# Third-stage attention on Trainium2: finished contexts turned in a bank of the exponentials' ring, copied by ScalarE and scaled by GpSimd

## The edit

The turned context no longer takes a bank of VectorE's ring. `line_up` walks through the schedule once and gives each piece and each turn the one of banks 3 to 5 that came free first (in the last quad banks 0 to 2 belong to it too). ScalarE copies the turned half with its sums (17 of every 32 columns) to `c_raw`, in the order of the exponentials; VectorE takes the reciprocals from `c_raw`, five of its own units after the turn; GpSimd multiplies and writes `ctx`. The very last half keeps the old way, with TensorE, VectorE and a bank of its own. VectorE's ring is 49 entries a quad instead of 51. The loops over quads and the counts on semaphores follow from this. Parts left out below: three semaphores, and the same walk over the schedule in the loops of VectorE and TensorE.

```diff
@@ -1236,6 +1236,8 @@
         batches = [(0, 0), (1, 0), (0, 1), (1, 1), (0, 2), (0, 3), (1, 2), (1, 4), (1, 5), (1, 6), (1, 7), (1, 3)]
         NBATCH = len(batches)
         HALF0 = batches.index((0, 3))
+        RAW1 = 4
+        BEHIND = 5
         PIECES = NBATCH * QH
         DIAG = TILES * QH
 
@@ -1246,8 +1248,7 @@
 
         LATE = len(units(range(QH)))
         FIRST = LATE + 1 + len(units(range(1)))
-        RING = len(units(range(QH))) + 3
-        assert RING % SLOTS == 0
+        RING = len(units(range(QH))) + 1
 
         def schedule(ahead, beyond, behind=True):
 
@@ -1291,25 +1292,46 @@
 
 
         PIECE_BANKS = (3, 4, 5)
-        LAST_BANKS = PIECE_BANKS + tuple(u for u in range(SLOTS) if u != (FIRST - 1) % SLOTS)
-
-        def piece_banks(n):
-            return LAST_BANKS if n == QUADS - 1 else PIECE_BANKS
-
-        def slot_of(n, behind, k):
-
-            return (FIRST - 1) % SLOTS if n == QUADS - 1 else (FIRST - behind + k) % SLOTS
-
-        def read_before(n, used):
-
-            return used if n == QUADS - 1 else used - (SLOTS - 1)
-
-        def before_step(n, behind):
-
-            shorter = len(units(range(1))) if isinstance(n, int) and n == QUADS - 1 else 0
-            return n * RING + (FIRST - behind - shorter)
-
-
+
+        def follows(n):
+
+            return n < QUADS - 1, n < QUADS - 2, n > 0
+
+        def slot_of(n, k):
+
+            return (before_step(n) + k) % SLOTS
+
+        def before_step(n):
+
+            shorter = len(units(range(1))) if n == QUADS - 1 else 0
+            return n * RING + FIRST - shorter
+
+        TAIL = (QUADS - 1, 1)
+        line = {}
+        line_bank = []
+        line_before = []
+
+        def line_up():
+
+            used = {bank: None for bank in PIECE_BANKS}
+            for n in range(QUADS):
+                if n == QUADS - 1:
+                    used.update({(before_step(n) + u) % SLOTS: "unit" for u in range(SLOTS)})
+                for what, a in schedule(*follows(n)):
+                    key = {"piece": ("piece", n, a), "turn": ("turn", n, a), "last turn": ("turn", n - 1, a)}.get(what)
+                    if key is None:
+                        continue
+                    bank = min(used, key=lambda b: used[b] if isinstance(used[b], int) else -1)
+                    line[key] = len(line_bank)
+                    line_before.append(used[bank])
+                    used[bank] = len(line_bank)
+                    line_bank.append(bank)
+
+        line_up()
+
+        def pieces_done(n, p):
+
+            return line["piece", n, p] + 1
 
         with ExitStack() as sc_:
             qs = [quad0_q] + [sb(f"qs{u}", [P, QH, S], BF16, stack=sc_) for u in range(1, 4)]
@@ -1321,7 +1343,8 @@
             mp = sb("c_mp", [QH * TILES, 3, P], BF16, stack=sc_)
             mr = sb("c_mr", [QH * TILES, P], stack=sc_)
             ot = sb("c_ot", [P, S], stack=sc_)
-            rec = sb("c_rec", [P, 2, TILES // 2 * QH], stack=sc_)
+            rec = sb("c_rec", [P, 3, TILES // 2 * QH], stack=sc_)
+            raw = sb("c_raw", [P, 2, TILES // 2, QH, HD + 1], stack=sc_)
 
             c_ld = [sem(f"c_ld{u}") for u in range(4)]
             c_one = sem("c_one")
...
@@ -1398,12 +1424,25 @@
                                 continue
                             for h in range(QH):
                                 p = m * QH + h
-                                wait_apart(pool, c_ex, n * PIECES + (p + 1), passed_p)
+                                wait_apart(pool, c_ex, pieces_done(n, p), passed_p)
                                 blk = pt[:, p % (2 * QH), 0:P]
                                 nc.gpsimd.affine_select(out=blk, in_=blk, compare_op=ALU.is_ge, fill=0.0, base=0,
                                                         pattern=[[1, P]], channel_multiplier=-1).then_inc(c_af, 1)
                                 d += 1
+                            if m == RAW1 and n:
+                                scale(n - 1, 1)
+                        scale(n, 0)
                         assert d == DIAG
+
+                    def scale(n, half):
+
+                        pool.wait_ge(c_rec, n * 2 + half + 1)
+                        from_ = raw[:, half, :, :, :]
+                        to = ctx[:, n // 2, half * 4:half * 4 + 4, n % 2 * QH * HD:(n % 2 + 1) * QH * HD]\
+                            .rearrange("p t (h d) -> p t h d", d=HD)
+                        nc.gpsimd.tensor_tensor(to, from_[:, :, :, 0:HD],
+                                                rec[:, half, :].rearrange("p (t h o) -> p t h o", h=QH, o=1)
+                                                .broadcast_to([P, TILES // 2, QH, HD]), ALU.mult).then_inc(c_ctx, 1)
 
                     for n in range(0, QUADS):
                         mask(n, 0)
@@ -1416,22 +1455,38 @@
                         nc.scalar.activation(ot[:, half * 512:(half + 1) * 512], psum[:, 6 + half, :],
                                              ACT.Copy).then_inc(c_oe, 1)
 
-                    def step(n, last=None):
-                        for m, (half, j) in enumerate(batches):
-                            w = span(half, j)[1]
-                            for h in range(QH):
-                                p = m * QH + h
-                                act.wait_ge(c_sb, n * PIECES + (p + 1))
-                                bank = piece_banks(n)[p % len(piece_banks(n))]
-                                nc.scalar.activation(pt[:, p % (2 * QH), 0:w], psum[:, bank, 0:w], ACT.Exp, scale=SCALE3).then_inc(c_ex, 1)
-                            if m == 1 and last is not None:
-                                contexts(last, 1)
+                    def context(n, half):
+
+                        k = line["turn", n, half]
+                        act.wait_ge(c_sb, k + 1)
+                        if n:
+                            act.wait_ge(c_ctx, n * 2 + half - 1)
+                        c4 = psum[:, line_bank[k], :].rearrange("p (t h w) -> p t h w", h=QH, w=VW)
+                        nc.scalar.activation(raw[:, half, :, :, :], c4[:, :, :, 0:HD + 1],
+                                             ACT.Copy).then_inc(c_ex, 1)
+
+                    def exponentials(n, p):
+
+                        m, h = divmod(p, QH)
+                        k = line["piece", n, p]
+                        w = span(*batches[m])[1]
+                        act.wait_ge(c_sb, k + 1)
+                        nc.scalar.activation(pt[:, p % (2 * QH), 0:w], psum[:, line_bank[k], 0:w], ACT.Exp,
+                                             scale=SCALE3).then_inc(c_ex, 1)
+                        if h == QH - 1:
+                            if m == 1 and n:
+                                contexts(n - 1, 1)
                             if m == HALF0 + 2:
                                 contexts(n, 0)
 
-                    step(0)
-                    for n in range(0, QUADS - 1):
-                        step(n + 1, n)
+                    for n in range(QUADS):
+                        for what, a in schedule(*follows(n)):
+                            if what == "piece":
+                                exponentials(n, a)
+                            elif what == "turn":
+                                context(n, a)
+                            elif what == "last turn":
+                                context(n - 1, a)
                     contexts(QUADS - 1, 1)
 
                 @block.vector
@@ -1459,38 +1514,50 @@
                         ch.link(nc.vector.tensor_copy(mp[:, 1, :], mr[:, :]))
                         nc.vector.tensor_tensor(mp[:, 2, :], mr[:, :], mp[:, 1, :], ALU.subtract).then_inc(c_mp, 1)
 
-                    def context(pair, i, half, slot, used):
-
-                        dve.wait_ge(c_ap, used + 1)
-                        c4 = psum[:, slot, :].rearrange("p (t h w) -> p t h w", h=QH, w=VW)
-                        r4 = rec[:, half, :].rearrange("p (t h o) -> p t h o", h=QH, o=1)
+                    def tail_context():
+
+                        n, half = TAIL
+                        dve.wait_ge(c_tt, 1)
+                        c4 = psum[:, PIECE_BANKS[0], :].rearrange("p (t h w) -> p t h w", h=QH, w=VW)
+                        r4 = rec[:, 2, :].rearrange("p (t h o) -> p t h o", h=QH, o=1)
                         ch.link(nc.vector.reciprocal(r4, c4[:, :, :, HD:HD + 1]))
-                        o = ctx[:, bass.ds(pair, 1), half * 4:half * 4 + 4, i * QH * HD:(i + 1) * QH * HD]\
-                            .rearrange("p o t (h d) -> p (o t) h d", d=HD)
+                        o = ctx[:, n // 2, half * 4:half * 4 + 4, n % 2 * QH * HD:(n % 2 + 1) * QH * HD]\
+                            .rearrange("p t (h d) -> p t h d", d=HD)
                         nc.vector.tensor_tensor(o, c4[:, :, :, 0:HD], r4.broadcast_to([P, 4, QH, HD]),
                                                 ALU.mult).then_inc(c_ac, 1)
 
-                    def step(n, u, pair, pair_last, ahead=True, beyond=True):
```

(120 more changed lines are left out.)

## The program it belongs to

```python
def _L1_attn_ref(hidden_states, qkv_w, qkv_b, out_w, out_b):
    B, S, E, H = (2, 256, 512, 32)      # the input's S is 1024
    ...
    q = _rope(q, cos, sin)
    k = _rope(k, cos, sin)
    scores = jnp.einsum('bqhd,bkhd->bhqk', q, k) * scale
    causal = jnp.tril(jnp.ones((s, s), dtype=scores.dtype))
    scores = scores + (1.0 - causal) * MASK_VAL
    probs = jax.nn.softmax(scores, axis=-1)
    ctx = jnp.einsum('bhqk,bkhd->bqhd', probs, v).reshape(b, s, e)
    return ctx @ out_w + out_b
```

## The kernel as it stood

| | before |
| --- | --- |
| median of 3 runs | 719.31 us (719.24 to 719.43) |
| the profiled execution, its own time | 718.67 us |
| its span on the slowest core, core 3 | 716.6 us (706.3 to 716.6 over the cores) |
| busy over the span: PE, DVE, ACT, POOL | 601.8, 494.9, 284.3, 263.6 us |
| turned contexts, start of the first and of the last | 412.7 and 636.4 us of the span |

### One profiled run, no edit

The page is one execution under the profiler, slowest core; times in us unless marked ns, Lnnn a source line. Parts: engine busy times, 40 slices in busy tenths (PEclk is TensorE's granted clock), DMA queues, the critical chain, the costliest instruction groups (busy, mean ns, idle before and its releaser), DMA issues. The chain is left out here.

```text
span 716.6 us, 9983 instructions; the slowest of 8 cores (706.3 to 716.6 us)
## 1 busy us (share of the span) xinstructions
PE 601.8 (84%) x3276; PEld 361.4 (50%) x3276; DVE 494.9 (69%) x1178; ACT 284.3 (40%) x614; POOL 263.6 (37%) x379
## 2 busy tenths in 40 slices
PE   3788527999999899799468969999999999979846
PEld 2566416898989778688212323333333333235543
DVE  2499996646363777977879857888888887016854
ACT  1341121313231421222201736766667766954311
POOL 0569831114141417456370222232323233322760
PEclk9899775999998999899655989999999999999857
DMA  8501107000000201417479967254270000000000
GB/s 205 187 30 59 59 17 180 2 1 1 1 1 0 59 1 59 134 45 203 143 161 156 176 179 118 35 86 75 48 119 3 1 2 2 2 1 0 1 0 29
DMA packets 46627, 46.31 MB, mean 65 GB/s; under 512 B 8048, under 2 KB 33520, under 8 KB 46576
## 3 DMA queue, kind: packets, MB, share of 16 engines
q1 hardware_dynamic: 46576, 45.68, 28.2%
HBM read 34.46 MB, written 11.01 MB: 63 GB/s over the span
## 5 line engine op out<-in xcount | busy, mean ns | idle before, releaser
L1426 ACT ACTIVATE c_pt<-psum 128x512 f32<-128x512 f32 (+3 forms) x384 | 163.0, 495 | 102.0 <-PE psum L1546 100.7
L1403 POOL TENSOR_SCALAR_AFFINE_SELECT c_pt<-c_pt 128x128 f32<-128x128 f32 x256 | 72.1, 292 | 185.2 <-ACT c_pt L1426 180.3
L173 DVE CUSTOM_DVE_ANT_0 c_junk<-psum,mixed 128x512 bf16<-128x512 f32 (+3 forms) x240 | 110.9, 484 | 28.6 <-PE psum L164 28.3
L164 PE MATMUL psum<-ks,qs 96*128 96x512 bf16 (+3 forms) x288 | 92.5, 344 | 6.9 <-DVE row_mx L176 3.7
L176 DVE TENSOR_REDUCE row_mx<-psum 128x1 f32<-128x512 f32 x128 | 87.7, 686 | 14.1 <-PE psum L164 13.5
L1546 PE MATMUL psum<-qs,ks 99*128 99x512 bf16 (+3 forms) x288 | 82.4, 332 | 6.9 <-DMA qs<-c_mp 6.2
L1561 PE MATMUL psum<-c_pt,vs 128*32 128x512 f32 (+3 forms) x768 | 82.5, 502 | 2.8 <-ACT c_pt L1426 2.0
L1546 PEld LDWEIGHTS psum<-qs,ks 99*128 99x128 bf16 x288 | 26.4, 98 | 64.9 <-ACT c_pt L1426 40.8
L943 POOL TENSOR_TENSOR b_room<-b_room 128x256 f32<-128x256 f32 x32 | 21.3, 669 | 100.3 <-ACT b_room L1007 100.3
L164 PEld LDWEIGHTS psum<-ks,qs 96*128 96x128 bf16 x288 | 28.3, 99 | 46.9 <-DVE row_mx L173 19.1
L446 POOL TENSOR_TENSOR a_prod<-a_qkv 128x2048 f32<-128x2048 f32 x8 | 39.2, 4897 | 34.7 <-DVE a_qkv L350 33.2
(11 more groups left out here) (227 smaller groups left out, 1238.2 us busy)
## 6 DMA issues: line engine op xcount, KB each, us to landing
ks<-k_scr SPq DMA_DIRECT2D x36, 128.0 KB, 4.5
qs<-q_scr SPq DMA_DIRECT2D x36, 128.0 KB, 7.0
v_scr<-b_v SPq DMA_DIRECT2D x8, 512.0 KB, 3.1
vs<-v_scr SPq DMA_DIRECT2D x8, 512.0 KB, 9.0
stage<-in_w SPq DMA_DIRECT2D x6, 512.0 KB, 10.9
stage<-in_up SPq DMA_DIRECT2D x4, 512.0 KB, 13.9
stage<-in_down SPq DMA_DIRECT2D x4, 512.0 KB, 3.4
q_scr<-b_room SPq DMA_DIRECT2D x6, 256.0 KB, 2.9
```

The source lines that it names most:

```text
L164: return nc.tensor.matmul(psum_part[:, 0:hi - lo], q[0:KR, h, i * P:(i + 1) * P], k[0:KR, h, lo:hi], start=True, stop=True)
L173: return nc.vector.tensor_tensor_reduce(out=junk[:, 0:w], in0=psum_part[:, 0:w], in1=causal[:, 512 - w:512], scale=1.0, scalar=-3.4e38, op ...
L1403: nc.gpsimd.affine_select(out=blk, in_=blk, compare_op=ALU.is_ge, fill=0.0, base=0, pattern=[[1, P]], channel_multiplier=-1).then_inc(c_af, 1)
L1426: nc.scalar.activation(pt[:, p % (2 * QH), 0:w], psum[:, bank, 0:w], ACT.Exp, scale=SCALE3).then_inc(c_ex, 1)
```

## Measured

Change in run time: -0.65%.

| | before | changed |
| --- | --- | --- |
| first comparison | 719.37 us | ratio 0.9935 (0.991 to 0.996), 714.9 us as the mean of the two executions compared |
| second comparison, in a later round | 719.9 us (mean of 10) | ratio 0.9972 (0.9928 to 1.0016), 718.1 us (mean of 7) |
| all compared executions, mean | 719.4 us (37) | 717.3 us (9) |
| mean of the eight cores' spans in them | 711.6 us | 708.8 us |
| stretch of the attention (below) | 187.36 us, 187.0 to 187.9 | 185.68 us, 185.4 to 186.1 |

The account below looks back on a forecast made before the run. It took TensorE, VectorE and ScalarE, coupled through two rings of three PSUM banks, to set the pace together. A gain of 4.5 us on VectorE less 2.3 us charged for ScalarE gave -2.2 us: 717.1 us, range 713.0 to 720.7.

Parts of the forecast that it names:

- neither ring rules alone: Attention: TensorE, VectorE and ScalarE are coupled through two rings of three PSUM banks, and neither ring alone sets the pace.
- the step that let the weight loads' waits tell more than the matmul records: TensorE: matmul records (33.7 of 35 us) start while the one before runs; weight loads' waits in 210 us tell more.
- two thirds of the removed waits or of the freed time come back: VectorE's ring: about 4.5 us gained, as VectorE, losing a 424 ns product per context, is the busier partner.
- its bounds: VectorE's side: at most 7.8 us from waits of 0.56 us per context, or 5.9 us of freed VectorE time.
- ScalarE's copies and the turns in its ring cost 2.3 us: Exponentials' ring: fifteen copies, 5.7 us, and a bank filled by four transposes; much fits ScalarE's 30% idle, 2.3 us charged.
- GpSimd's product is free: GpSimd gets fifteen products of about 670 ns each, on an engine that mostly waits; nothing charged.
- The last quad: Exponentials get a sixth bank there, worth some tenths of a us, which the two extra copies use up.
- The strongest way to the other side: Exponentials' ring pays 14 x 0.38 plus about 0.2 us a turn, VectorE's time lost waiting: about 721.5 us; slower: 0.19.

## Review

### Why the prediction was right, and where its sizes were wrong

The prediction was 717.1 us, 2.2 us faster, from a gain of 4.5 us on VectorE's side less 2.3 us on ScalarE's. The kernel did get faster: the ratio to before was 0.9935 (0.991 to 0.996) in the first comparison and 0.9972 (0.9928 to 1.0016) in the second, and over all compared executions the means are 719.4 and 717.3 us. Below, *the stretch* is the time on each core from ScalarE's copy of the second quad's first finished half to its last such copy, as the median of the eight cores.

**The main cause is the product that VectorE no longer does.** It takes 0.42 us per turned context. With the product alone put back on VectorE, and the bank, ScalarE's copy and the late reciprocal left as changed, the attention's stretch of seven quads went back from 185.68 us to 187.65 us, and to within 0.1 us of that on all eight cores; before the change it was 187.36 us. With the product made twice in the kernel before, it rose to 189.16 us. So eleven products under maxima, 4.6 to 5.2 us of VectorE's time, are worth 1.8 to 2.0 us.

**That neither ring rules alone: right.** Before the change, TensorE's weight loads waited 44.7 us for exponentials and 33.1 us for maxima in 210 us of attention. A microsecond of VectorE's products costs 0.38 to 0.39 us of time, one of ScalarE's copies some 0.15 us. But the step that let the weight loads' waits tell more than the matmul records was wrong. A load can wait while the matmuls ahead of it run: at one turn the loads of the transposes stood 0.84 us for a maximum before the change and 0.84 us for an exponential after it, and both times matmuls filled that time. The matmuls themselves waited 4.9 us from 450 to 600 us before the change: 2.1 us, five times 0.42 us, for scaled contexts, and 2.8 us for maxima. After it they waited 2.8 us for maxima and 0.2 us for a transfer. With the product put back on VectorE the waits for maxima were 4.7 us, and with the product made twice before the change both together were 6.4 us. That is where the gain lies. The Trainium skill, Perfetto Trace Analysis, in its section Identifying the Most-Contended Engine, calls TensorE's matmul busy share a poor measure of how close it is to its limit. No run here tests that limit; for what this change could win, the gaps between TensorE's matmul records told it: the five waits of 2.1 us that vanished, against 1.7 us by which the stretch got shorter.

**That two thirds of the removed waits or of the freed time come back, 4.5 us: the step that failed in size.** VectorE's side was worth 2.0 us. The sum took 6.7 us of waits for scaled contexts as time to be had. These were six waits counted twice, 4.2 us at the weight load and 2.5 us at the matmul of the same scores, and only in the 2.5 us did TensorE's matmuls stand still. It also counted fourteen contexts under maxima where there are thirteen, as the second half of the seventh quad is turned when the maxima are over; and two thirds of its bounds are 5.2 and 3.9 us, with 4.5 us between them. Of the freed 5.5 us, thirteen times 0.424, less than half came back because one product of two was hidden: only the first half's context in each quad held a matmul. With the turned context moved to a bank of the exponentials' ring, and VectorE doing all of its old work there, the stretch was 188.0 us, no shorter than before. What counted was VectorE's work and not the place of the turned context.

**That ScalarE's copies and the turns in its ring cost 2.3 us: also too high.** With the copy doubled, thirteen more of 0.39 us, the stretch rose by 0.7 us. Place and one copy together cost 0.3 us (187.65 against 187.36). The two errors lie in opposite directions. The forecast of 2.2 us is close to the 1.7 us of the stretch because they nearly cancel, which is luck.

**That GpSimd's product is free: right, as far as the waits show.** It took 619 ns, against 670 forecast from a product of the same size, and nothing waited for it. The Trainium skill, GPSIMD Engine Reference, section 4.1 Engine selection, says that GpSimd has no port to PSUM and is about twice as slow as VectorE on elementwise work with two inputs. Here the product reads ScalarE's copy in SBUF, and 619 ns against VectorE's median of 425 ns on that same copy is a ratio of 1.46; slower did not matter, as no engine needed `ctx` soon.

**The last quad: right to leave it out.** The time from ScalarE's copy of the seventh quad's first half to that of the eighth's went from 25.55 to 25.37 us, and the last half took 8.83 us against 8.65 us.

**The strongest way to the other side**, the exponentials' ring paying for copies and turns in full, did not come about, as the doubled copy shows. Its price was also wrong by its own terms: 14 times 0.58 us are 8.1 us, and 721.5 us is reached only if all of VectorE's freed 5.9 us come back as well; with that time lost in waits, as it says, it is 727.4 us.

What stays open is the rest of the whole time. The stretch gives 1.7 us; the first comparison gave 4.7 us, from two executions, and the pooled means 2.0 us with a standard error of 1.1 us. The mean of the cores' spans is sharper. It fell by 2.8 us over all compared executions, 1.1 us more than the stretch, with an uncertainty of half a microsecond. Two more turned contexts under maxima lie before the stretch; at the 0.18 us that one is worth in it, they would add some 0.4 us (an estimate). In the profiled executions the mean of the eight cores fell in both parts outside the stretch: the second quad's first-half copy started at 442.5 us before, and at 441.9 and 441.2 us in two executions of the changed kernel, and from the last copy to the end it took 81.3 us before, and 81.0 and 80.2 us. But that start also lay between 442.1 and 448.2 us in the other kernels, so one execution each does not settle it. Behind the attention the granted clock differs between cores (below). That was seen in the traces and not tested by a run.

### What to carry to other kernels

Where three engines share the pace through rings, price work by adding it once more and measuring the time: here a microsecond of VectorE was worth 0.4 us and one of ScalarE 0.15 us, which neither busy shares nor sums of waits had told. Before adding up waits, look whether TensorE's matmuls stand as well: here the weight loads' waits kept their sum (68.3 and 68.7 us in four quads), while the matmuls' waits of 2.1 us that went away matched the gain. Never add the wait of a weight load to that of its own matmul. Moving the turned context from one ring to the other only moved the wait; moving the product to an engine that nobody waits for paid. When the time is that of the slowest of eight cores, compare a stretch between two marks on every core: it told 1.7 us apart at once, where whole executions scatter by 2.3 us.

### What the hardware showed unexpectedly

About the last turned context TensorE idles in pieces, and the granted clock fell there from full, 2.4 GHz, to half, 1.2 GHz, on some cores and not on others. Two cores of one execution of the changed kernel, in windows of 2 us before and behind their last turn (its last transpose starts at 633.1 us on core 4, 631.2 us on core 6; the clock is the third number from the end):

```profile
core 4: us, PE busy (x) PEld busy (x) DVE busy (x) ACT busy (x) POOL busy (x), PEclk, DMA share, GB/s
631.00:633.00 2.00, 1.19 (x11) 0.31 (x4) 0.00 (x0) 0.60 (x1) 0.00 (x0) 1.00 0.00 0
633.00:635.00 2.00, 0.93 (x10) 0.72 (x8) 0.68 (x2) 0.00 (x0) 0.21 (x1) 1.00 0.00 0
```

```profile
core 6: us, PE busy (x) PEld busy (x) DVE busy (x) ACT busy (x) POOL busy (x), PEclk, DMA share, GB/s
629.00:631.00 2.00, 1.19 (x11) 0.34 (x4) 0.00 (x0) 0.60 (x1) 0.00 (x0) 0.97 0.00 0
631.00:633.00 2.00, 0.93 (x5) 0.55 (x4) 0.68 (x2) 0.00 (x0) 0.21 (x1) 0.50 0.00 0
```

TensorE was 1.19 us busy in the 2 us before on both, and then the clock stayed full on one and was halved on the other. Behind that the same 0.93 us of busy time hold ten records on core 4 and five on core 6. In that execution the four cores that kept the clock full took 79.6 to 79.9 us from the last copy to the end, and the four that lost it 82.0 to 82.4 us. In the profiled execution of the kernel before all eight lost it, seven of them for a shorter time, and took 81.0 to 82.2 us. So some 2.5 us of a core's time, more than the change is worth, went with what the clock did at one short lull. The clock is not all of it, as cores that kept it full took 77 to 80 us in other executions.

From PSUM, VectorE's product took 424 ns. From ScalarE's copy in SBUF it took the same 425 ns, except where one of GpSimd's zeroings of `c_pt`, also in SBUF, had started some 36 ns before it; there it took about 530 ns. With the product put back on VectorE that happened five times in the stretch, at the same places on all eight cores. Where a zeroing started 3 to 9 ns behind such a product instead, the zeroing took some 570 ns instead of 290 and the product 425. Products that read PSUM overlapped zeroings too, before the change, and kept 424 ns, and the zeroings 294 ns. At one slow place (four zeroings in one line) and at one without any, on core 6:

```profile
515.66 1.10 POOL L1429 TENSOR_SCALAR_AFFINE_SELECT c_pt<-c_pt 128x128 f32<-128x128 f32 x4 [0.62 <-ACT c_pt L1473]
...
516.50 0.53 DVE L1535 TENSOR_TENSOR ctx<-c_raw,c_rec 128x256 f32<-128x256 f32 x1
...
531.75 0.42 DVE L1535 TENSOR_TENSOR ctx<-c_raw,c_rec 128x256 f32<-128x256 f32 x1
```

So when both engines work in SBUF, the one that starts later takes longer; no run varied this on purpose. These slower products cost VectorE 0.5 us more in the stretch. At 0.39 us each that is 0.2 us (an estimate), so most of the 0.3 us put down to place and copy may be this.
